# A recommender's two recurrent networks on one core: x turned by VectorE after a round trip through DRAM, gates left in PSUM, the third attention layer one step later

## The chip, the cores and the metric

One of the eight cores of a Trainium2 chip runs the whole program. The metric is the device time of one execution in microseconds, as the median of several runs. Before the change it is 552.78 us (three runs, 552.77 to 553.98).

## What is computed

512 users have 50 recent items each. Per time step an item's 128 features are gathered from a table; a GRU runs over them; every GRU state is scored against the candidate by a three-layer attention net; a second recurrent net (called aug here) runs over the same states with its update gate scaled by the score; a small dense net ends it.

```python
def gru_step(h, x):
    r = sigmoid(x @ W_ir + h @ W_hr + b_r)
    z = sigmoid(x @ W_iz + h @ W_hz + b_z)
    n = tanh(x @ W_in + b_in + r * (h @ W_hn + b_hn))
    return (1 - z) * n + z * h
unit = concat(hs, cand, hs - cand, hs * cand)
att  = sigmoid(prelu(prelu(unit @ W1 + b1) @ W2 + b2) @ W3 + b3)
def aug_step(h, x, s):                   # x = GRU state, s = its score
    r = sigmoid(concat(x, h) @ Wr + br)
    u = s * sigmoid(concat(x, h) @ Wu + bu)
    h_hat = tanh(concat(r * h, x) @ Wh + bh)
    return (1 - u) * h + u * h_hat
# then: dense(concat(user, cand, h_final)) -> batch norm -> prelu, twice, -> dense
```

All states and gates are tiles of 128 features (partitions) by 512 users (columns) in fp32.

## The kernel before

Every engine has one queue written out by hand; a function `step(i, k)` per engine emits its part of time step t = 8i + k, and `run` emits the first steps, a loop of eight steps per pass, and the rest. Semaphores tie the queues together. In step t the GRU works on x(t), and the aug net, which runs `LAG` = 5 steps behind, works on state s = t - 5. Three of every four steps are alike; in the fourth (called step A below: t a multiple of 4) the attention net runs for the four states just finished, and the step after it is called step B.

Products that feed back are made exact by splitting: a tile is split into `x_hi` (rounded to fp32r) and `x_lo` (what is left), and `exact` makes three fp32r matmuls of them. The order in a steady step, engine by engine, before the change:

- TensorE (`steady_step`): recurrent part of r, of n (`ps_nh`), of z; input part of n (`ps_nx`); in step A attention layer 1 (`attention_1`); aug reset gate (`ps_a`, blocks ARX, ARH), aug update gate (`ps_au`, AUX, AUH); in A layer 2; input part of the next r (IR); aug candidate (AHX and AHH, again in `ps_a`, hence a wait on `ar_ready`); input part of the next z (IZ); the transposition of x two steps ahead (`turn_x`, L688: four 128x128 transposes from `rows` into `ps_x`); in A layer 3 (`scores_at_once`).
- ScalarE: `x_hi` (L364), r, `ah_hi` (L402), z, n, `ar`, `au`, `h_hi`, in A the two halves of layer 2's output, `hhat`, in A the score (L378).
- VectorE: `x_lo` (L507), `rhn` (L570), `ah_lo` (L574), `n_pre` (L578), `zh` (L586), in A three operations of layer 1's output (L525, L530, L532), `zn` (L592), `rh` (L599), `h` (L603), `hc` = h * cand (`product`, L545), `h_lo` (L622), in A layer 2's output `o2` (`second_output`, L539), `su` (L633), `keep` (L637), `take` (L641), `ah` (L645). `su` waits for the score of its state, spread over the partitions.
- GpSimd (POOL): gathers the four chunks of x(t + 4) by indirect DMA (L317), after a one-column multiplication `pace` (L348) that waits for `h`.
- SyncE (SP): once per four steps stores the score in DRAM (L284) and reads it back four times, spread over 128 partitions (`score_all`, L288).

Of the kernel before, what the change touches and what calls it, by code (L numbers as in the profile page):

```python
# [31 lines left out]
FIRST = LAG + 1  # L32
# [3 lines left out]
WHOLE = T - LAG  # L36
HALVES = (slice(0, B // 2), slice(B // 2, B))
# [12 lines left out]
def recommender(nc, recent_idx, user_idx, cand_idx, user_emb, cand_emb, recent_emb,  # L50
# [7 lines left out]
    with ExitStack() as ctx:  # L58
# [39 lines left out]
        fix_rows = sb("fix_rows", [P, 2, NC, P])  # L98
        x_hi = sb("x_hi", [P, 2, B], fp32r)
# [43 lines left out]
        pace = sb("pace", [P, 1])  # L143
# [27 lines left out]
        paced = sem("paced")  # L171
# [89 lines left out]
        def _(sp):  # L261
# [18 lines left out]
            for g in range(-(-T // G)):  # L280
# [14 lines left out]
        def _(pool):  # L295
# [42 lines left out]

            def step(i, k):
                t = RING * i + k  # L340
                if (k + 1) % AHEAD == 0 and exists(i, k + 1 + AHEAD):
                    place_indices(i, k + 1 + AHEAD)
                    pool.wait_ge(idx_copied, (RING // AHEAD) * i + (k + 1) // AHEAD + 2)
                if exists(i, k + AHEAD):
                    if not opening(i, k):
                        pool.wait_ge(h_ready, t)
                        count(pool, paced, t - LAG)
                        nc.gpsimd.tensor_tensor(pace[:], identity[:, 0:1], identity[:, 0:1], ALU.mult).then_inc(paced, 1)  # L348
                    elif k == AHEAD:
                        pool.wait_ge(h_ready, 1)  # L350
                    gather(i, k + AHEAD)
# [8 lines left out]
        def _(act):  # L360
            def split_x(i, k):

                act.wait_ge(x_turned, RING * i + k + 1)
                nc.scalar.activation(x_hi[:, k % 2, :], ps_x[:], ACT.Copy).then_inc(x_hi_ready, 1)  # L364
# [22 lines left out]
            def step(i, k):  # L387
# [6 lines left out]
                if not opening(i, k) and exists(i, k + 1):  # L394
                    split_x(i, k + 1)
# [583 lines left out]
```

## Time and profile before

| | before |
|---|---|
| median of the runs | 552.78 us |
| the profiled execution | 552.54 us, span of its instructions 550.7 us |
| TensorE busy | 533.8 us (97%), 2319 matmul instructions |
| VectorE busy | 493.8 us (90%), 827 |
| ScalarE busy | 318.2 us (58%), 504 |
| GpSimd busy | 251.6 us (46%), 269 |
| granted TensorE clock | full in all 40 slices of the span |

Busy time of an engine is the time in which it had an instruction in work. Matmuls overlap each other in the records, so that their durations don't add up to the time; the distance from the start of one to the start of the next is what counts. The chain of waits follows the last instruction back to what released it, step by step.

### The profile page before, as it was taken

The page shows a single profiled execution, that of the slowest core. Times are in us where ns is not written, and L with a number is a line of the kernel's source. Part 1 is how long each engine was busy: PE and PEld are TensorE (multiplying, and loading weights), DVE is VectorE, ACT ScalarE, POOL GpSimd, SP SyncE. Part 2 cuts the span into 40 slices and gives each one's busy share as a digit, 9 for nine tenths or more (in the row PEclk, how much of TensorE's full clock was granted, in tenths as well). Part 3 has the DMA queues.
Part 4 walks back from the last instruction along what each step waited for, and adds up shares of the span by engine and source line. Part 5 has one row for each costly group of instructions (what it writes and reads, how often), then busy time and mean ns, then how long its engine had stood idle before and what let it go on. Part 6 is the DMA issues. An engine that isn't in the chain of part 4 may idle for free.

```text
span 550.7 us, 7427 instructions
## 1 busy us (share of the span) xinstructions
PE 533.8 (97%) x2319; PEld 372.0 (68%) x2319; DVE 493.8 (90%) x827; ACT 318.2 (58%) x504; POOL 251.6 (46%) x269
## 2 busy tenths in 40 slices
PE   5889999999999999999999999999999999999997
PEld 2455676776776776767767766767767767766684
DVE  6579799999999999999999999999999999999666
ACT  1354565665666665666656656656656656665443
POOL 6777855454364463553653644634535545000000
PEclk9999999999999999999999999999999999999999
DMA  5323411423521312322213224223204306002100
GB/s 117 50 51 51 124 24 30 105 23 31 101 26 32 95 29 44 80 33 62 60 35 79 43 31 85 41 27 96 35 22 99 35 19 115 1 0 79 39 1 0
DMA packets 15739, 28.26 MB, mean 51 GB/s; under 512 B 5302, under 2 KB 5687, under 8 KB 15724
## 3 DMA queue, kind: packets, MB, share of 16 engines
q0 software_dynamic: 6656, 13.64, 18.1%
q1 hardware_dynamic: 9068, 14.44, 8.1%
q8 instruction: 7, 0.11, 0.1%
q14 instruction: 8, 0.07, 0.0%
HBM read 27.96 MB, written 0.11 MB: 51 GB/s over the span
## 4 chain that ended last, share of the span: by engine, by line
PE 81%; DVE 11%; issue 3%; ACT 2%; DMA 2%; SPq 0%; DVEq 0%; ACTq 0%
PE ps_a L826 6%; PE ps_a L697 4%; PE ps_z L699 4%; PE ps_z L698 3%; PE ps_z L697 3%; PE ps_au L699 3%; PE ps_au L697 3%; PE ps_au L698 3%; PE ps_a L698 3%; PE ps_a L699 3%; PE ps_x L688 3%; PE ps_att L753 2%; PE ps_r L791 2%; PE ps_a L814 2%; PE ps_r L697 2%
## 5 line engine op out<-in xcount | busy, mean ns | idle before, releaser
L317 POOL DMA_INDIRECT rows<-recent_emb,idx_now x200 | 215.3, 1076 | 54.4 <-issue 47.9
L348 POOL TENSOR_TENSOR pace<-identity 128x1 f32<-128x1 f32 x41 | 23.9, 583 | 152.4 <-DVE h L603 152.4
L414 ACT ACTIVATE n<-n_pre,sm 128x512 f32<-128x512 f32 x50 | 36.2, 724 | 51.9 <-DVE n_pre L578 51.9
L432 ACT ACTIVATE h_hi<-h 128x512 fp32r<-128x512 f32 x50 | 31.6, 632 | 26.2 <-DVE h L603 25.0
L364 ACT ACTIVATE x_hi<-ps_x 128x512 fp32r<-128x512 f32 x50 | 29.6, 593 | 29.3 <-PE ps_x L688 29.3
L826 PE MATMUL ps_a<-rh,w 128*128 128x512 f32 x90 | 45.9, 591 | 0.0
L428 ACT ACTIVATE au<-ps_au,sm 128x512 f32<-128x512 f32 x50 | 34.4, 688 | 18.0 <-PE ps_au L699 17.3
L425 ACT ACTIVATE ar<-ps_a,sm 128x512 f32<-128x512 f32 (+1 forms) x50 | 32.7, 654 | 20.3 <-PE ps_a L814 10.4
L570 DVE SCALAR_TENSOR_TENSOR rhn<-ps_nh,sm,r 128x512 f32<-128x512 f32 x50 | 37.1, 743 | 7.0 <-PE ps_nh L762 4.9
L438 ACT ACTIVATE hhat<-ps_a,sm 128x512 f32<-128x512 f32 x45 | 31.0, 688 | 19.2 <-PE ps_a L826 17.8
L599 DVE TENSOR_TENSOR rh<-ar,ah 128x512 f32<-128x512 f32 (+1 forms) x55 | 35.0, 637 | 7.6 <-ACT ar L425 7.6
L398 ACT ACTIVATE r<-ps_r,bias_r 128x512 f32<-128x512 f32 x50 | 34.2, 683 | 11.7 <-PE ps_r L761 5.4
L592 DVE SCALAR_TENSOR_TENSOR zn<-z,n 128x512 f32<-128x512 f32 x50 | 34.5, 691 | 6.6 <-ACT n L414 6.6
L645 DVE TENSOR_TENSOR ah<-take,keep 128x512 f32<-128x512 f32 (+1 forms) x55 | 34.9, 642 | 4.7
L697 PE MATMUL ps_a<-h_hi,w_hi 128*128 128x512 f32 (+1 forms) x95 | 38.2, 402 | 0.0
L402 ACT ACTIVATE ah_hi<-ah 128x512 fp32r<-128x512 f32 x44 | 27.7, 629 | 18.1 <-DVE ah L645 18.0
L622 DVE TENSOR_TENSOR h_lo<-h,h_hi 128x512 fp32r<-128x512 f32 x50 | 34.6, 691 | 3.1 <-ACT h_hi L432 1.7
L697 PE MATMUL ps_z<-x_hi,w_hi 128*128 128x512 f32 x50 | 37.3, 746 | 0.0
L699 PE MATMUL ps_a<-h_lo,w_hi 128*128 128x512 f32 (+1 forms) x95 | 36.9, 388 | 0.0
L698 PE MATMUL ps_a<-h_hi,w_lo 128*128 128x512 f32 (+1 forms) x95 | 36.9, 388 | 0.0
L545 DVE TENSOR_TENSOR hc<-h,cand_t 128x512 f32<-128x512 f32 x50 | 34.4, 694 | 2.3
L637 DVE SCALAR_TENSOR_TENSOR keep<-su,ah 128x512 f32<-128x512 f32 (+1 forms) x55 | 34.9, 643 | 1.7
(222 smaller groups left out, 1409.6 us busy)
## 6 DMA issues: line engine op xcount, KB each, us to landing
score_all<-score_dram SPq DMA_DIRECT2D x50, 256.0 KB, 3.8
rows<-recent_emb,idx_now POOLq DMA_INDIRECT x200, 3.6
w<-weights SPq DMA_DIRECT2D x1, 512.0 KB, 3.7
w<-weights SPq DMA_DIRECT2D x1, 256.0 KB, 3.5
score_dram<-score SPq DMA_DIRECT2D x13, 8.0 KB
w<-weights SPq DMA_DIRECT2D x1, 192.0 KB, 2.7
idx_raw<-recent_idx SPq DMA_DIRECT2D x1, 100.0 KB, 2.0
w<-att_w SPq DMA_DIRECT2D x1, 64.0 KB, 3.3
```

The lines of the kernel that those rows point to most:

```text
L317: nc.gpsimd.indirect_dma_start(rows[:, k % RING, c, :], None, recent_emb, bass.IndirectOffsetOnAxis(ap=idx_now[:, (k // AHEAD) % 2, k % AH ...
L414: nc.scalar.activation(n[:], n_pre[:], ACT.Tanh, bias=col(IH_N)).then_inc(n_ready, 1)
L570: nc.vector.scalar_tensor_tensor(out=rhn[:], in0=ps_nh[:], scalar=col(HH_N), in1=r[:], op0=ALU.add, op1=ALU.mult).then_inc(rhn_ready, 1)
L592: nc.vector.scalar_tensor_tensor(out=zn[:], in0=z[:], scalar=1.0, in1=n[:], op0=ALU.subtract, op1=ALU.mult).then_inc(zn_ready, 1)
L599: nc.vector.tensor_tensor(rh[:, cols], ar[:, cols], old[:, cols], ALU.mult).then_inc(rh_ready, 1)
L622: nc.vector.tensor_tensor(h_lo[:, slot, :], h[:, slot, :], h_hi[:, slot, :].bitcast(fp32), ALU.subtract).then_inc(h_lo_ready, 1)
L637: nc.vector.scalar_tensor_tensor(out=keep[:, cols], in0=su[:, cols], scalar=1.0, in1=old[:, cols], op0=ALU.subtract, op1=ALU.mult).then_in ...
L645: nc.vector.tensor_tensor(new[:, cols], take[:, cols], keep[:, cols], ALU.subtract).then_inc(ah_ready, 1)
L697: mm(ps[:, cols], w_hi[:, block_, :], hi[:, cols], start=start, stop=False)
L698: mm(ps[:, cols], w_lo[:, block_, :], hi[:, cols], start=False, stop=False)
L699: return mm(ps[:, cols], w_hi[:, block_, :], lo[:, cols], start=False, stop=stop)
L826: mm(ps_a[:], w[:, W_AHH, :], rh[:], start=False, stop=True).then_inc(ah_done, 1)
```

## The change

- x(t) from t = 8 on isn't transposed by TensorE. SP stores the gathered rows in DRAM (`store_x`) and reads them back in four DMAs whose pieces are 32 floats long, so that each 32x32 block stands where its transpose belongs (`square_x`); VectorE then transposes the blocks in place (`turn_x`, two steps ahead, between `keep` and `take`). `x_t` is now in SBUF; `x_hi` is made of it on ScalarE, behind `ah_hi` instead of ahead of r, and `x_lo` on GpSimd.
- `hc` moves from VectorE to GpSimd, one step later. `pace` goes; the gathers stand around the two new operations.
- z, the aug gates and what is made of them (`zn`, `su`, `take`) are written over the gates' own PSUM banks instead of into SBUF. The aug candidate goes into `ps_x`, which is free now. TensorE gets the waits that follow from the longer life of the banks.
- On TensorE n's input part goes ahead of z's recurrent part. `attention_3` moves from the end of step A into step B behind n's recurrent part, and the score on ScalarE between `x_hi` and z. `o2` moves behind the turn of x; `su` moves ahead of `h_lo`, except in step B, where its score is the one just made.
- One step more stands ahead of the loop (`FIRST`), which leaves four loop passes instead of five, with more steps written out behind it.

```diff
-FIRST = LAG + 1
+FIRST = LAG + 2
+TURNED = LAG + 3
+SLOTS = 4
+SQUARE = 32
...
+            def store_x(t):
+                slot = t % SLOTS
+                sp.wait_ge(gathered[t % RING], 16 * NC * (t // RING + 1))
+                if t >= TURNED + SLOTS:
+                    sp.wait_ge(x_turned, t - SLOTS + 1)
+                sp.dma_start(x_dram[slot].rearrange("(c p) d -> p c d", p=P), rows[:, t % RING]).then_inc(x_stored, 16)
+            def square_x(t):
+                slot = t % SLOTS
+                sp.wait_ge(x_stored, 16 * (t - TURNED + 1))
+                source = x_dram[slot].rearrange("(c b) (i d) -> i b c d", b=SQUARE, d=SQUARE)
+                for j in range(P // SQUARE):
+                    sp.dma_start(x_square[SQUARE * j:SQUARE * (j + 1), slot, :].rearrange("b (c d) -> b c d", d=SQUARE),
+                                 source[j]).then_inc(x_squared[slot], 16)
+            for t in range(TURNED - AHEAD, T + LAG):
+                if TURNED <= t + AHEAD < T:
+                    store_x(t + AHEAD)
+                if t % G == 0:
+                    spread_scores(t // G - 1)
+                if TURNED <= t + AHEAD < T:
+                    square_x(t + AHEAD)
...
+            def split_x(i, k):                       # GpSimd
+                pool.wait_ge(x_hi_ready, RING * i + k + 1)
+                nc.gpsimd.tensor_tensor(x_lo[:, k % 2, :], x_t[:, k % 2, :], x_hi[:, k % 2, :].bitcast(fp32), ALU.subtract)
+            def product(i, k):
+                pool.wait_ge(h_lo_ready, RING * i + k + 1)
+                nc.gpsimd.tensor_tensor(hc[:, k % G, :], h[:, k % RING, :], cand_t[:], ALU.mult).then_inc(hc_ready, 1)
...                                                  # GpSimd, one step
+                    gather(i, k + AHEAD, range(0, 2))
+                    product(i, k - 1)
+                    gather(i, k + AHEAD, range(2, 3))
+                    split_x(i, k + 1)
+                    gather(i, k + AHEAD, range(3, NC))
...
+            def turn_x(i, k):                        # VectorE
+                dve.wait_ge(x_squared[k % SLOTS], ...)
+                nc.vector.transpose(x_t[:, k % 2, :], x_square[:, k % SLOTS, :]).then_inc(x_turned, 1)
...
+                input_gate(i, k, ps_nx, W_IN, n_pre_ready, True).then_inc(nx_done, 1)
                 exact(ps_z, W_HZ, hi, lo, False, True).then_inc(z_done, 1)
-                input_gate(i, k, ps_nx, W_IN, n_pre_ready, True).then_inc(nx_done, 1)
...
-                pe.wait_ge(ar_ready, s + 1)
-                exact(ps_a, W_AHX, state_hi, state_lo, True, False)
+                count(pe, hhat_ready, s)
+                exact(ps_x, W_AHX, state_hi, state_lo, True, False)
                 pe.wait_ge(rh_ready, s + 1)
-                mm(ps_a[:], w[:, W_AHH, :], rh[:], start=False, stop=True).then_inc(ah_done, 1)
+                mm(ps_x[:], w[:, W_AHH, :], rh[:], start=False, stop=True).then_inc(ah_done, 1)
                 if exists(i, k + 1):
+                    pe.wait_ge(h_ready, t + 1)
                     input_gate(i, k + 1, ps_z, W_IZ, z_ready, False)
-                if exists(i, k + 2):
-                    pe.wait_ge(x_lo_ready, t + 2)
+                if by_pe(i, k + 2):
+                    pe.wait_ge(hhat_ready, s + 1)
                     turn_x(i, k + 2)
-                if scores_at_once(i, k):
-                    attention_3(i, k - 1)
```

## Rows read from the trace of the kernel before

**Rows 1.** The page's part 1: busy us, share of the span, instructions.
```profile
PE 533.8 (97%) x2319; PEld 372.0 (68%) x2319; DVE 493.8 (90%) x827; ACT 318.2 (58%) x504; POOL 251.6 (46%) x269
```

**Rows 2.** The page's part 4: shares of the span in the chain, by engine.
```profile
PE 81%; DVE 11%; issue 3%; ACT 2%; DMA 2%; SPq 0%; DVEq 0%; ACTq 0%
```

**Rows 3.** The chain in order of time, 290 to 312: start, us, what.
```profile
303.21 0.86 PE ps_a L826 x2
...
304.76 0.44 PE ps_x L688 x4
```

**Rows 4.** Timeline, VectorE, an ordinary step: start, us, line, out<-in [idle before <-releaser].
```profile
301.93 0.68 DVE L603 TENSOR_TENSOR h<-zh,zn 128x512 f32<-128x512 f32 x1
...
303.39 0.69 DVE L622 TENSOR_TENSOR h_lo<-h,h_hi 128x512 fp32r<-128x512 f32 x1
...
305.32 0.69 DVE L641 TENSOR_TENSOR take<-su,hhat 128x512 f32<-128x512 f32 x1
306.11 0.69 DVE L645 TENSOR_TENSOR ah<-take,keep 128x512 f32<-128x512 f32 x1
...
307.98 0.68 DVE L574 TENSOR_TENSOR ah_lo<-ah,ah_hi 128x512 fp32r<-128x512 f32 x1
308.58 0.68 DVE L578 TENSOR_TENSOR n_pre<-ps_nx,rhn 128x512 f32<-128x512 f32 x1
...
310.05 0.69 DVE L592 SCALAR_TENSOR_TENSOR zn<-z,n 128x512 f32<-128x512 f32 x1 [0.19 <-ACT n L414]
...
311.26 0.68 DVE L603 TENSOR_TENSOR h<-zh,zn 128x512 f32<-128x512 f32 x1
```

**Rows 5.** Timeline, ScalarE, the same step.
```profile
306.84 0.63 ACT L402 ACTIVATE ah_hi<-ah 128x512 fp32r<-128x512 f32 x1 [0.21 <-DVE ah L645]
```

**Rows 6.** Timeline, VectorE, a step A.
```profile
287.69 0.68 DVE L586 TENSOR_TENSOR zh<-z,h 128x512 f32<-128x512 f32 x1
...
290.13 0.69 DVE L592 SCALAR_TENSOR_TENSOR zn<-z,n 128x512 f32<-128x512 f32 x1
...
293.95 0.77 DVE L539 SCALAR_TENSOR_TENSOR att_o<-att_n,att_na,att_p 128x512 f32<-128x512 f32 x1 [0.47 <-ACT att_n L385]
```

**Rows 7.** Timeline, VectorE: the same `h` four steps behind the first of rows 4.
```profile
342.09 0.68 DVE L603 TENSOR_TENSOR h<-zh,zn 128x512 f32<-128x512 f32 x1
```

**Rows 8.** Timeline, ScalarE: a score.
```profile
215.82 0.68 ACT L378 ACTIVATE score<-ps_att,sm 4x512 f32<-4x512 f32 x1 [1.47 <-PE ps_att L753]
```

**Rows 9.** Timeline, SyncE: the same score's four spreading DMAs.
```profile
218.23 1.74 SPq L288 DMA_DIRECT2D score_all<-score_dram  x4
```

**Rows 10.** DMA issues by line, 218.1 to 218.5: xcount, KB each, us to landing.
```profile
score_all<-score_dram SPq DMA_DIRECT2D x1, 256.0 KB, 3.1
```

**Rows 11.** The page's part 6: the same DMAs over the whole span, median to landing.
```profile
score_all<-score_dram SPq DMA_DIRECT2D x50, 256.0 KB, 3.8
```

**Rows 12.** Timeline, GpSimd: two executions of the one-column `pace`.
```profile
131.49 0.19 POOL L348 TENSOR_TENSOR pace<-identity 128x1 f32<-128x1 f32 x1 [4.72 <-DVE h L603]
...
302.78 0.62 POOL L348 TENSOR_TENSOR pace<-identity 128x1 f32<-128x1 f32 x1 [5.32 <-DVE h L603]
```

**Rows 13.** Groups by line, GpSimd: busy us, mean ns of one, idle before.
```profile
L317 POOL DMA_INDIRECT rows<-recent_emb,idx_now x200 | 215.3, 1076 | 54.4 <-issue 47.9 <-POOL idx_now L310 0.8
...
L300 POOL TENSOR_SCALAR_AFFINE_SELECT identity<-identity 128x128 f32<-128x128 f32 x1 | 0.3, 292 | 0.2 <-POOL identity L298 0.2
```

**Rows 14.** DMA queues, 8 to 10 us: packets, MB, share of 16 engines.
```profile
q1 hardware_dynamic: 185, 0.01, 5.7%
```

**Rows 15.** DMA queues, 304 to 312 us, a step's gathers.
```profile
q0 software_dynamic: 128, 0.26, 28.7%
```

**Rows 16.** Groups by line and form, VectorE: busy us, mean ns of one, idle before.
```profile
L603 DVE TENSOR_TENSOR h<-zh,zn 128x512 f32<-128x512 f32 x50 | 34.2, 684 | 0.5
L578 DVE TENSOR_TENSOR n_pre<-ps_nx,rhn 128x512 f32<-128x512 f32 x50 | 34.2, 684 | 1.3 <-PE ps_nx L699 0.8
...
L497 DVE TENSOR_TENSOR w_lo<-w,w_hi 128x1024 fp32r<-128x1024 f32 x1 | 1.2, 1226 | 0.0
```

More of the change, by code:

```diff
@@ L170, in recommender @@
         fix_gathered = [sem("user_gathered"), sem("cand_gathered")]
-        paced = sem("paced")
+        x_stored = sem("x_stored")
+        x_squared = [sem(f"x_squared{j}") for j in range(SLOTS)]
         aug_zeroed, table_loaded = map(sem, ("aug_zeroed", "table_loaded"))
@@ L226, in opening, with starts_group, by_pe, homed @@
             return isinstance(i, int) and RING * i + k < LAG
+        def starts_group(i, k):
+            return k % G == 0
+        def by_pe(i, k):
+            return isinstance(i, int) and RING * i + k < TURNED
+        def homed(i, k):
+            return exists(i, k) and not (isinstance(i, int) and RING * i + k == T - 1)
         def first_scores(i, k):
@@ L277, in _, with spread_scores @@
                 sp.dma_start(w3_diag[block_j, j:j + 1], att_w3).then_inc(att_loaded, 16)
-            for g in range(-(-T // G)):
+            def spread_scores(g):
                 sp.wait_ge(score_ready, g + 1)
@@ L343, in step @@
                     pool.wait_ge(idx_copied, (RING // AHEAD) * i + (k + 1) // AHEAD + 2)
+                if exists(i, k - 1) and not opening(i, k - 1):
+                    product(i, k - 1)
                 if exists(i, k + AHEAD):
[L345 to L351, printed above, removed]
+                    gather(i, k + AHEAD, range(2, 3))
+                if exists(i, k + 1) and not by_pe(i, k + 1):
+                    split_x(i, k + 1)
+                if exists(i, k + AHEAD):
+                    gather(i, k + AHEAD, range(3, NC))
                 if opening(i, k) and k == 0:
@@ L393, in step @@
                     nc.scalar.activation(user_t[:], ps_x[:], ACT.Copy).then_inc(fix_copied, 1)
-                if not opening(i, k) and exists(i, k + 1):
-                    split_x(i, k + 1)
                 if gru:
@@ L402, in step @@
                         nc.scalar.activation(ah_hi[:], ah[:, (k - 1 - LAG) % 2, :], ACT.Copy).then_inc(ah_hi_ready, 1)
+                if not opening(i, k) and exists(i, k + 1):
+                    split_x(i, k + 1)
                 if opening(i, k) and k > 0:
@@ L563, in step @@
                     scale_rest()
-                if not opening(i, k) and exists(i, k + 1):
+                if not opening(i, k) and exists(i, k + 1) and by_pe(i, k + 1):
                     split_x(i, k + 1)
@@ L602, in step @@
                     dve.wait_ge(zn_ready, t + 1)
-                    nc.vector.tensor_tensor(h[:, slot, :], zh[:], zn[:], ALU.subtract).then_inc(h_ready, 1)
-                if gru and not opening(i, k):
-                    if k % G == 0:
-                        dve.wait_ge(att1_done, group(i, k))
-                    product(i, k)
+                    nc.vector.tensor_tensor(h[:, slot, :], zh[:], share[:], ALU.subtract).then_inc(h_ready, 1)
+                if gru and aug and not starts_group(i, k - LAG):
+                    scale(i, k)
                 if opening(i, k) and k == 0:
@@ L644, in step @@
                         dve.wait_ge(take_ready, aug_count(s, p))
-                        nc.vector.tensor_tensor(new[:, cols], take[:, cols], keep[:, cols], ALU.subtract).then_inc(ah_ready, 1)
+                        nc.vector.tensor_tensor(new[:, cols], taken[:, cols], keep[:, cols], ALU.subtract).then_inc(ah_ready, 1)
                 if opening(i, k) and k == G:
```

82 lines of the change are left out of this document (55 added, 27 removed).

## The prediction

> **What bounds the kernel now.** I read the busy shares first: TensorE is in work 97% of the span, VectorE 90% [rows 1]. The chain of waits is 81% TensorE and 11% VectorE [rows 2], so the end is set by TensorE, and VectorE is close. The timeline of one ordinary step shows how close: `h` to `h` takes 311.26 - 301.93 = 9.33 us [rows 4], and VectorE waits for nothing in it but 0.19 us for n. Four steps, with the attention work of steps A and B, take 342.09 - 301.93 = 40.16 us [rows 4, 7]. Both engines are full in that period; whichever is relieved, the other decides. So the question is what VectorE needs for four steps after the change.
>
> **TensorE.** In the chain the transposition of x costs 0.44 us a step [rows 3]. It goes for x(8) to x(49), turned in steps 6 to 47: 42 steps, 10.5 periods of four. TensorE alone would then need 40.16 - 4 x 0.44 = 38.40 us for four steps. Its new order (n's input part ahead of z's, layer 3 moved by a few matmuls) issues the same matmuls. Of its new waits, those on `rh`, `ah` and `hhat` of the step before have passed already, since TensorE needed a product of these earlier in the old order too. The one new one is IZ's wait on `h`: behind it stand IZ and the next step's r. `h` starts two VectorE intervals of 0.60 behind `zn` [rows 4], one behind `rh`; the AHH pair, which waits for the same `rh`, holds TensorE 0.86 us [rows 3] in between. I put it at nothing; without that cover it costs at most one interval, 0.60 a step.
>
> **VectorE, an ordinary step.** Out go `x_lo` and `hc`, in comes the turn of x: 13 operations for 14. But the step isn't shortened by the difference of their times alone, because waits that the two removed operations filled come to light. Walked from `ah` to the next `ah`, from the start of one to the start of the next:
> - `ah` to `ah_lo`: `ah_hi` starts 0.73 behind `ah`, takes 0.63 [rows 4, 5], plus 0.03 to hand over (n's end at 310.02 to `zn` at 310.05 is as much): 1.39. Only `rhn` lies between.
> - `ah_lo` to `n_pre` 0.60; `n_pre` to `zn` 1.47, in which n is made; `zn` to `h` 1.21; `h` to `h_lo` 1.46, in which `h_hi` is made and `su` now hides [rows 4].
> - `h_lo` to `keep` and `keep` to the turn: 0.60 each, as between independent operations [rows 4].
> - the turn to `take`: T. No row shows VectorE transposing. Its bounds are the common interval of 0.60 [rows 4] and 1.23, the one operation with twice the columns [rows 16], if it were to make two passes. It reads one operand of 512 columns, so the 512-column duration of 0.68 [rows 16] is nearest: T = 0.68.
> - `take` to `ah` 0.79 [rows 4].
>
> The sum is 1.39 + 0.60 + 1.47 + 1.21 + 1.46 + 0.60 + 0.60 + 0.68 + 0.79 = 8.80 us, against 9.33.
>
> **Steps A and B.** In A three operations of layer 1 stand between `zh` and `zn`: 2.44 us [rows 6], and `n_pre` to `zh` is 0.60, so 3.04 stand where 1.47 did: +1.57. `o2` adds 0.77 behind the turn; its wait of 0.47 for ScalarE [rows 6] is covered there by `keep` and the turn. In B the score is later than before: on ScalarE it now follows `ah_hi` and `x_hi`. From A's `ah`: `ah_hi` done at 1.36, `x_hi` 0.63 more (as `ah_hi`), the score 0.68 [rows 8] to 2.67, the spreading DMA issued 1.73 after the score's end [rows 8, 9] at 4.40, landed 3.1 later [rows 10] at 7.50. `su` of step B can't start before, and `keep`, which needs it, starts 0.79 behind it (as `ah` behind `take`) at 8.29. In an ordinary step `keep` is reached at 1.39 + 0.60 + 1.47 + 1.21 + 1.46 + 0.60 = 6.73. So B loses 1.56 in waiting; behind `su` on VectorE queue `keep`, the turn, `take`, `ah`, and TensorE's ARH of the next step waits for the last. With the median landing of 3.8 [rows 11] it loses 2.26. The score also stands ahead of z on ScalarE, which holds up `zn` in B by up to 0.68; that lies inside the same wait.
>
> **The sum.** Four steps: 4 x 8.80 + 1.57 + 0.77 + 1.56 = 39.10 us. That is above TensorE's 38.40, so VectorE decides. It saves 40.16 - 39.10 = 1.06 a period, over 10.5 periods 11.1 us. The profiled execution took 552.54 us (span 550.7, 1.84 around it), 0.24 below the median of the runs: 552.54 - 11.1 = 541.4. With T from 0.60 to 0.79 (as `take` to `ah`) and the landing from 3.1 to 3.8 a period takes 38.8 to 40.2: 538 to 552.
>
> **GpSimd** loses `pace` and gets two operations of 512 columns. A gather takes (215.3 + 54.4) / 200 = 1.35 us [rows 13], four 5.4. No row shows a wide two-operand operation there. The 128-column selection took 0.292 [rows 13], 2.3 ns a column: one pass over 512 columns 1.17, two passes 2.34. Four gathers and two one-pass operations make 7.7 of the 9.8 us that a step has on average; two-pass ones 10.1. I take one pass, as the selection reads and writes one. The Trainium skill (GPSIMD Engine Reference, section "Elementwise — side-by-side cycle accounting") has 4497 ns for a two-operand operation of 2048 columns, an estimate of 1.12 for 512, which no run here shows; by it the sum stays. VectorE can hold GpSimd up: `pace`, one column, took 0.19 us once and 0.62 while `hc` read two SBUF operands [rows 12], so a clash costs about 0.5. With gates in PSUM only `h_lo`, `ah_lo` and the attention operations read two.
>
> **The way through DRAM.** SP stores x(t + 4) when its gathers have landed, with the score's spreading queued behind in A, and the four reads behind that. Gather, store and read at 3.8 each, the landing of as many KB [rows 11], make 11.4 against the two steps (19.6) until the turn. Behind a spreading the reads are issued 4.40 + 1.74 [rows 9] after A's `ah` and land, with the spreading's 4 ahead, some 14 after it; the turn that needs them is at about 8.8 + 8.3 + 0.6 = 17.7. The reads have 2048 pieces of 128 B a step. On this queue 185 packets, most of them as small (the `w_diag` loads) or smaller, took 5.7% of 16 engines for 2 us [rows 14]: 10 ns each, 1.3 us a step over 16 engines. The upper bound is a gather's 512 B piece: 28.7% of 16 engines for 8 us over 512 pieces [rows 15], 72 ns, which makes 9.2. I take the lower, the nearest in size and queue.
>
> The longer unrolled part and the moved closing transposition I put at nothing: they lie outside the steady steps. What writing `zn`, `su` and `take` into PSUM costs no row shows. I take nothing, since reading PSUM costs nothing [rows 16]; from above I bound it by 0.79 - 0.60 = 0.19 for each, the most by which neighbouring intervals of a step differ with no other engine waited for [rows 4]. For the two on VectorE's path, `zn` and `take`, that is 4 x 0.38 = 1.52 a period, 40.62: 557.4, inside the range.
>
> **Rivals.**
> - *TensorE decides after all*, because the score comes early enough for B not to wait: the 0.44 is all that counts, 4 x 0.44 x 10.5 = 18.5 us, 534.0. For it: the chain is 81% TensorE [rows 2]. Against: the walk of VectorE. 0.09.
> - *Slower: the turn itself.* It stands on VectorE's path in every step, so T counts four times a period. The gain is used up at T = 0.68 + 1.06 / 4 = 0.95; at two passes, 1.23, a period is 41.30, 1.14 longer, 12.0 us in all: 564.5. Against: the reads and writes of any 512-column operation take 0.68 [rows 16]. 0.12.
> - *Slower: gates in PSUM.* `n_pre` reads PSUM and `h` doesn't, and both take 684 ns [rows 16]; what a write costs no row tells. If each of `zn`, `rh`, `h`, `keep`, `take` and `ah` took 0.065 more, a period would take 1.56 more, 40.66: 5.3 us in all, 557.8. The Trainium skill (VectorE: DVE Perf Modes, section on the TRN2 errata) has this rule, 120 cycles ahead of the columns for a PSUM source where SBUF has 58, 62 cycles at 0.96 GHz; for sources the trace disagrees by the two 684s. 0.08.
> - *GpSimd becomes the bound*: two passes and a clash for each operation, 10.1 + 1.0 = 11.1 a step, 44.4 a period: 597. It decides from about 2.35 us an operation, waiting included. 0.05.
> - *The small pieces saturate the DMA engines*: at 72 ns the reads 9.2, the store and the gathers 2.3 each, the spreading 0.8 make 14.6 a step instead of 10.04, 42 x 4.6 = 193: 745. 0.04.
> - *Nothing is left*: the small new waits (`zn` on `zh`, the handover of the score) take the 0.26 a step that is to be gained: 552. 0.06.
>
> **How the numbers follow.** The forecast has 0.56, of which 0.05 lies at its upper edge within 0.3% of no change. 0.3%, 1.7 us, is about what a measurement of this kernel can tell. Faster: 0.51 + 0.09 = 0.60; same: 0.05 + 0.06 = 0.11; slower: 0.12 + 0.08 + 0.05 + 0.04 = 0.29. The range, 531 to 566, leaves out GpSimd, the DMA engines and the outer half of the turn's case, some 0.15, and a little below.
>
> **What would show it.** An ordinary step of 8.8 us from `h` to `h`; TensorE's share below 97% and VectorE's no lower than now; the turn at 0.7; in each step B a wait of `su` for the spreading DMA of about a microsecond; GpSimd's operations at 1.2 and waiting for `h_lo`. I am wrong if the turn waits for `x_squared` or `x_lo` holds up IR, if `su` doesn't wait, or if VectorE's intervals at PSUM tiles differ from 0.60.

## The result and the profile after

| | before | after |
|---|---|---|
| median of the runs | 552.88 us (n = 4) | 548.3 us (547.34 to 548.97, n = 4) |
| the profiled execution | 552.54, span 550.7 | 547.34, span 545.5 |
| GpSimd busy | 251.6 us (46%) | 323.7 us (59%) |
| x transposed in steady steps by | TensorE, 0.44 a step on its path | VectorE, 0.70 |

After to before is 0.9911, 95% interval 0.989 to 0.9932: 4.6 us faster, where the sum had 11.1 (541.4). The engines' busy shares and the chain, from the page of the kernel after:

```profile
PE 523.2 (96%) x2151; PEld 355.1 (65%) x2151; DVE 470.7 (86%) x782; ACT 312.9 (57%) x504; POOL 323.7 (59%) x315
PE 29%; DVE 28%; issue 15%; ACT 10%; DMA 8%; POOL 8%; DVEq 0%; SPq 0%; ACTq 0%
```

TensorE's share of the chain fell from 81% [rows 2] to 29%: no engine decides alone any more. Neither line says where 7 us of the gain went. That comes out when the span is cut at instructions that both kernels have, the starts of `h` and `ah` in the timelines (us; the last `ah` is made in two halves, and the first counts):

| stretch | before | after | difference |
|---|---|---|---|
| start to `h` of step 5 | 59.87 | 59.03 | -0.84 |
| `h` of step 5 to `h` of step 8 | 30.69 | 35.97 | +5.28 |
| `h` of step 8 to `h` of step 49 | 411.73 | 400.02 | -11.71 |
| `h` of step 49 to the last `ah` | 36.33 | 37.36 | +1.03 |
| the last `ah` to the end | 12.08 | 13.12 | +1.04 |

**The steady steps gave what the sum said** (11.1); some 7 us were lost between steps 5 and 8 and at the end. The 0.84 ahead of step 5 isn't shown to be the change's: in the runs below `h` of step 5 starts anywhere from 58.87 to 60.50. An ordinary step, VectorE's timeline after (columns as in [rows 4]):

```profile
309.59 0.68 DVE L682 TENSOR_TENSOR h<-zh,ps_z 128x512 f32<-128x512 f32 x1
310.19 0.69 DVE L618 TENSOR_TENSOR ps_au<-ps_au,score_all 128x512 f32<-128x512 f32 x1
311.04 0.69 DVE L699 TENSOR_TENSOR h_lo<-h,h_hi 128x512 fp32r<-128x512 f32 x1 [0.16 <-ACT h_hi L494]
311.65 0.68 DVE L711 SCALAR_TENSOR_TENSOR keep<-ps_au,ah 128x512 f32<-128x512 f32 x1
312.25 0.70 DVE L611 STREAM_TRANSPOSE x_t<-x_square 128x512 f32<-128x512 f32 x1
312.87 0.67 DVE L720 TENSOR_TENSOR ps_au<-ps_au,hhat 128x512 f32<-128x512 f32 x1
313.64 0.69 DVE L724 TENSOR_TENSOR ah<-ps_au,keep 128x512 f32<-128x512 f32 x1
...
315.04 0.69 DVE L648 TENSOR_TENSOR ah_lo<-ah,ah_hi 128x512 fp32r<-128x512 f32 x1
315.65 0.68 DVE L652 TENSOR_TENSOR n_pre<-ps_nx,rhn 128x512 f32<-128x512 f32 x1
...
317.12 0.70 DVE L670 SCALAR_TENSOR_TENSOR ps_z<-ps_z,n 128x512 f32<-128x512 f32 x1 [0.19 <-ACT n L474]
...
318.33 0.68 DVE L682 TENSOR_TENSOR h<-zh,ps_z 128x512 f32<-128x512 f32 x1
```

From `h` to `h` 8.74 us, where 9.33 stood [rows 4]; the turn takes 0.70 and the next operation starts 0.62 behind it. Over 32 steps (12 to 44) a period of four takes 38.96 on average; before it took 40.15.

**The start.** The chain of waits after, 55 to 67 us (start, us, what):

```profile
55.22 1.31 POOL rows L356
...
56.84 3.37 DMA rows<-recent_emb,idx_now
60.23 0.40 SPq L311
...
60.67 1.99 DMA score_dram<-score
62.69 3.37 DMA score_all<-score_dram
66.08 0.71 DVE ps_au L618
```

SyncE's timeline before, in the same place:

```profile
58.36 0.26 SPq L284 DMA_DIRECT2D score_dram<-score  x1
59.80 1.79 SPq L288 DMA_DIRECT2D score_all<-score_dram  x4
```

ScalarE had made the first score by 57.52 after the change (56.84, 0.68 long) and by 58.33 before, where it was stored at once. After it SP's queue has the store of x(8) (L311) ahead, which waits until GpSimd's last gather of x(8) has landed at 60.2. So the score lies for 3.1 us, is stored at 60.67 and spread from 62.69, and VectorE's `su` (L618) waits 4.91 us for it, with `keep`, `ah` and all that follows behind. While it waits, TensorE runs dry, and its granted clock falls. The stretches 66 to 78 us after (columns: stretch, us, busy us and instructions of PE, PEld, DVE, ACT, POOL, then PEclk, DMA share, GB/s):

```profile
66.00:70.00 4.00, 0.47 (x3) 0.18 (x2) 2.78 (x4) 0.87 (x2) 3.23 (x4) 0.86 1.09 224
70.00:74.00 4.00, 2.76 (x6) 1.75 (x7) 3.52 (x6) 1.94 (x4) 1.96 (x3) 0.50 0.79 129
74.00:78.00 4.00, 4.00 (x13) 2.86 (x13) 3.07 (x6) 1.34 (x3) 0.19 (x1) 0.79 0.37 62
```

0.50 is the lower of its two levels, 1.2 GHz for 2.4. **The end** holds three things. In the last GRU step the gates lie in SBUF again, and GpSimd makes its last `hc`; the timeline after:

```profile
497.07 0.68 DVE L618 TENSOR_TENSOR su<-au,score_all 128x512 f32<-128x512 f32 x1
497.23 1.66 POOL L389 TENSOR_TENSOR hc<-h,cand_t 128x512 f32<-128x512 f32 x1 [8.80 <-DVE h_lo L699]
...
497.79 1.66 DVE L711 SCALAR_TENSOR_TENSOR keep<-su,ah 128x512 f32<-128x512 f32 x1
```

Both took 1.66 us; `keep` takes 0.69 elsewhere, `hc` 1.30. TensorE's attention products then start late:

```profile
499.04 1.06 PE L821 MATMUL ps_att<-h,w_hs 128*32 128x512 f32 x8 [0.27 <-POOL hc L389]
```

That is 4.02 behind `h` of step 49, where it was 3.36 before. TensorE waits 0.27 for the late `hc`. The products ahead end 0.33 later than before, because the transposition of the users' rows, moved behind the wait for `hhat`, starts 2.39 behind `h` instead of 1.43. And behind the last `ah` the clock falls once more (stretches of after, columns as above):

```profile
532.00:534.00 2.00, 1.64 (x6) 1.00 (x5) 1.18 (x4) 0.65 (x1) 0.00 (x0) 0.77 0.02 4
534.00:536.00 2.00, 2.00 (x6) 1.53 (x6) 1.15 (x4) 0.29 (x1) 0.00 (x0) 0.50 0.00 0
```

### The profile page after: what moved, and what is told of

Same layout as the page of the kernel before. It is cut to its first block, busy times and chain, and to the rows that moved or that the text cites. A ratio compares the mean times of both kernels' runs of the same rounds, so it can differ in the third digit from the quotient of the medians.

```text
span 545.5 us, 7313 instructions
## 1 busy us (share of the span) xinstructions
PE 523.2 (96%) x2151; PEld 355.1 (65%) x2151; DVE 470.7 (86%) x782; ACT 312.9 (57%) x504; POOL 323.7 (59%) x315
## 3 DMA queue, kind: packets, MB, share of 16 engines
q1 hardware_dynamic: 119948, 36.47, 29.2%
HBM read 38.97 MB, written 11.12 MB: 92 GB/s over the span
## 4 chain that ended last, share of the span: by engine, by line
PE 29%; DVE 28%; issue 15%; ACT 10%; DMA 8%; POOL 8%; DVEq 0%; SPq 0%; ACTq 0%
POOL rows L356 7%; DMA score_all<-score_dram 5%; DVE ah L724 4%; DVE keep L711 4%; DVE ps_au L720 4%; ACT ah_hi L459 3%; ACT h_hi L494 3%; DVE h L682 3%; DVE n_pre L652 3%; DMA score_dram<-score 2%; PE ps_x L905 2%; ACT n L474 2%; DVE h_lo L699 2%; PE ps_au L778 1%; PE ps_au L777 1%
## 5 line engine op out<-in xcount | busy, mean ns | idle before, releaser
L356 POOL DMA_INDIRECT rows<-recent_emb,idx_now x200 | 198.4, 992 | 48.5 <-issue 38.9
L381 POOL TENSOR_TENSOR x_lo<-x_t,x_hi 128x512 fp32r<-128x512 f32 x42 | 54.3, 1294 | 71.2 <-ACT x_hi L423 71.2
L389 POOL TENSOR_TENSOR hc<-h,cand_t 128x512 f32<-128x512 f32 x45 | 58.8, 1307 | 50.9 <-DVE h_lo L699 49.6
L905 PE MATMUL ps_x<-rh,w 128*128 128x512 f32 x90 | 45.9, 592 | 0.0
L500 ACT ACTIVATE hhat<-ps_x,sm 128x512 f32<-128x512 f32 x45 | 31.1, 690 | 21.1 <-PE ps_x L905 20.5
L474 ACT ACTIVATE n<-n_pre,sm 128x512 f32<-128x512 f32 x50 | 36.1, 721 | 11.7 <-DVE n_pre L652 11.7
L618 DVE TENSOR_TENSOR ps_au<-ps_au,score_all 128x512 f32<-128x512 f32 x44 | 30.5, 693 | 8.5 <-DMA score_all<-score_dram 7.4
L670 DVE SCALAR_TENSOR_TENSOR ps_z<-ps_z,n 128x512 f32<-128x512 f32 x45 | 31.4, 697 | 5.6 <-ACT n L474 4.3
L652 DVE TENSOR_TENSOR n_pre<-ps_nx,rhn 128x512 f32<-128x512 f32 x50 | 34.2, 685 | 0.7
L661 DVE TENSOR_TENSOR zh<-ps_z,h 128x512 f32<-128x512 f32 x45 | 30.8, 684 | 4.6 <-ACT ps_z L471 4.6
L648 DVE TENSOR_TENSOR ah_lo<-ah,ah_hi 128x512 fp32r<-128x512 f32 x44 | 30.5, 692 | 1.7
L678 DVE TENSOR_TENSOR rh<-ps_a,ah 128x512 f32<-128x512 f32 x45 | 30.6, 680 | 1.3 <-ACT ps_a L486 1.3
```

What stands on the lines that cost most here:

```text
L356: nc.gpsimd.indirect_dma_start(rows[:, k % RING, c, :], None, recent_emb, bass.IndirectOffsetOnAxis(ap=idx_now[:, (k // AHEAD) % 2, k % AH ...
L381: nc.gpsimd.tensor_tensor(x_lo[:, k % 2, :], x_t[:, k % 2, :], x_hi[:, k % 2, :].bitcast(fp32), ALU.subtract).then_inc(x_lo_ready, 1)
L389: nc.gpsimd.tensor_tensor(hc[:, k % G, :], h[:, k % RING, :], cand_t[:], ALU.mult).then_inc(hc_ready, 1)
L474: nc.scalar.activation(n[:], n_pre[:], ACT.Tanh, bias=col(IH_N)).then_inc(n_ready, 1)
L652: nc.vector.tensor_tensor(n_pre[:], ps_nx[:], rhn[:], ALU.add).then_inc(n_pre_ready, 1)
L905: mm(ps_x[:], w[:, W_AHH, :], rh[:], start=False, stop=True).then_inc(ah_done, 1)
```

## The experiments

Medians and ratios are to the kernel before on the same chip (552.35 to 553.01). "Period" is the mean of four steps over steps 12 to 44; it is 38.96 in the kernel after and 40.15 before.

**1. The first score goes ahead of the first store (e1_spread_first).** SP's loop only:

```diff
+                if t == TURNED - AHEAD:
+                    spread_scores(0)
                 if TURNED <= t + AHEAD < T:
                     store_x(t + AHEAD)
-                if t % G == 0:
+                if t % G == 0 and t > TURNED - AHEAD:
```

> Only SP's order changes: the first group's score is spread before x(8) is stored, not behind it. Theory Q (the steady steps gain what was forecast, about 1.1 us per four steps, and some 5 us are lost once, in steps 5 and 6, because the first score's spreading is queued on SP behind the store of x(8), which waits for the last gather of x(8); VectorE waits 4.9 us for it and TensorE's clock falls to half): the wait of su in step 5 falls from 4.9 us to about 1.5, the granted clock is full in the slice at 66 to 78 us, time 548.3 - 4.5 = 543.8. Rival D (the loss is spread over the steady steps, and the start only shifts work that is waited for anyway): the first turn of x(8) waits instead, time 548.

Measured 542.78 us (ratio 0.9822, 0.9809 to 0.9835), 5.5 less than after. Period 38.97, as after; step 5 to 8 31.42 instead of 35.97. VectorE's timeline there:

```profile
63.86 0.70 DVE L620 TENSOR_TENSOR ps_au<-ps_au,score_all 128x512 f32<-128x512 f32 x1 [1.23 <-DMA score_all<-score_dram]
...
68.07 0.69 DVE L569 TENSOR_TENSOR x_lo<-ps_x,x_hi 128x512 fp32r<-128x512 f32 x1 [1.18 <-ACT x_hi L425]
```

SP's order is 4.55 us of the 5.28. What is left of it, 0.73, I put down to the second row, which no run took out alone: x(7) is still turned by TensorE, VectorE's `x_lo` stands first in its step, and `x_hi`, now behind `ah_hi` on ScalarE, comes 1.18 too late. (Of the profiled execution's other differences 1.04 is gained at the end, where the clock stayed at 1.00 and the last `ah` to the end took 12.07, and 1.46 is lost ahead of step 5.)

**2. Gates in SBUF again (e2_gates_sbuf).** `z`, `ar`, `au`, `zn`, `su` and `take` each get their old tile; all else as after:

```diff
         def homed(i, k):
-            return exists(i, k) and not (isinstance(i, int) and RING * i + k == T - 1)
+            return False
...
-                    gate, share = (z, zn) if opening(i, k) else (ps_z, ps_z)
+                    gate, share = (z, zn)
```

> The gates and what is made of them (z, ar, au, zn, su, take) go back into SBUF tiles; all else as in the changed kernel. Theory P (VectorE's operations with two SBUF operands and GpSimd's wide operations hold each other up, as the one-column pace did with 0.19 against 0.62 us): GpSimd's two operations rise from 1.30 us to 1.8 or more, and VectorE operations that meet one take up to 1.3 us longer, twice a step: period of four 39.1 + 4 x 1.3 = 44 or more, time about 548 + 55 = 600. Milder, if only GpSimd waits: 1.8 us each, GpSimd stays below the step, 548 to 552. Rival (where the gates lie costs nothing): within 2 us of 548.

Measured 586.63 us (1.0625, 1.0608 to 1.0642), 38 slower than after; period 42.57. The timeline, GpSimd and VectorE:

```profile
323.25 1.29 POOL L389 TENSOR_TENSOR hc<-h,cand_t 128x512 f32<-128x512 f32 x1
323.60 1.49 DVE L618 TENSOR_TENSOR su<-au,score_all 128x512 f32<-128x512 f32 x1 [0.43 <-DMA score_all<-score_dram]
...
329.07 1.29 POOL L381 TENSOR_TENSOR x_lo<-x_t,x_hi 128x512 fp32r<-128x512 f32 x1 [3.13 <-ACT x_hi L423]
329.71 1.20 DVE L661 TENSOR_TENSOR zh<-z,h 128x512 f32<-128x512 f32 x1
```

and its groups by line, 80 to 490 us (busy us, mean ns):

```profile
L661 DVE TENSOR_TENSOR zh<-z,h 128x512 f32<-128x512 f32 x39 | 42.4, 1087 | 3.7 <-ACT z L471 3.7
L720 DVE TENSOR_TENSOR take<-su,hhat 128x512 f32<-128x512 f32 x39 | 38.5, 986 | 0.0
...
L389 POOL TENSOR_TENSOR hc<-h,cand_t 128x512 f32<-128x512 f32 x39 | 60.7, 1557 | 27.6 <-DVE h_lo L699 25.3 <-POOL idx_now L349 0.5
```

Where GpSimd started first, it kept its 1.29, and the VectorE operation with two SBUF operands ended 0.54 to 0.55 behind GpSimd's end: it stood still until then. In 27 of 38 steps of that stretch `keep` or `su`, each with two SBUF operands, had started first, and there `hc` took 1.61 to 1.82. So `hc` rose to 1.56 on the mean, and `x_lo` stayed at 1.29; 1.8 or more was expected for both. With a PSUM operand `zh` and `take` need 684 and 672 ns in the kernel after. So the gates in PSUM are what makes room for GpSimd's operations. The Trainium skill (SBUF — State Buffer, section "Who interferes with whom") has this rule: an operation of VectorE with two SBUF inputs contends with one of GpSimd that reads SBUF, for shared ports that are an exclusive lock, and the order of issue decides who blocks. These rows and the 1.66 of the end agree.

**3. The turn twice (e3_two_turns).** One line, into a tile that nobody reads:

```diff
+                nc.vector.transpose(x_spare[:, k % 2, :], x_square[:, k % SLOTS, :])
                 nc.vector.transpose(x_t[:, k % 2, :], x_square[:, k % SLOTS, :]).then_inc(x_turned, 1)
```

> Each turn of x is made twice on VectorE, the first into a tile that nobody reads. If VectorE's path decides in every steady step: one interval of about 0.61 more in 42 steps, 25.6 us, time 574. If TensorE decides and VectorE has the slack between 39.1 and 38.4 of a period at most the other way round: clearly less, 548 to 560.

Measured 570.82 us (1.0335, 1.032 to 1.0351), 22.5 more, 0.54 for each of 42 turns; period 41.22, 0.57 a step. VectorE's path decides in the steady steps.

**4 and 5. x turned by TensorE again (e4_x_on_pe, e7_x_on_pe_early).** `hc` stays on GpSimd, the gates in PSUM, the third layer late; the candidate goes back into `ps_a`:

```diff
-TURNED = LAG + 3
+TURNED = T
...
-                exact(ps_x, W_AHX, state_hi, state_lo, True, False)
+                exact(ps_a, W_AHX, state_hi, state_lo, True, False)
```

> The way of x through DRAM and VectorE's turn are undone: TensorE transposes every x again, x_lo is made by VectorE from PSUM, the aug candidate is back in its own bank with the reset gate in SBUF. hc stays on GpSimd, z and the update gate stay in PSUM, layer 3 stays in the next step, n's input part stays ahead of z's. Walk of VectorE: x_lo 0.60 more between ah and ah_lo (1.86 instead of 1.39), no turn (0.68 less): 8.6 an ordinary step. TensorE: 40.16 a period less its own waits of about 0.5: 39.7, so TensorE decides, 0.6 a period more than the changed kernel, +6.3, and the start's loss of 4.5 is gone, since SP has only scores: about 550. If moving hc to GpSimd was what gave the gain: 545 or less. If the way through DRAM is the whole gain: 553.

Measured 593.57 us (1.0736, 1.0719 to 1.0752): a miss of 44 us. VectorE's waits, 80 to 530 us (us in total, times, longest):

```profile
DVE x_lo L567 <- ACT x_hi L423: 48.7, 41, 1.3
```

`x_hi` had stayed behind `ah_hi` on ScalarE, where the change puts it; with `x_lo` at the head of VectorE's step this holds up every step by 1.2, as it does once in the kernel after (step 6). In the second kernel `x_hi` is ahead of r again:

> As e4_x_on_pe (x turned by TensorE in every step, no way through DRAM, hc on GpSimd, gates in PSUM, candidate in the bank of the reset gate), but with x_hi on ScalarE ahead of r again, as in the kernel before; VectorE makes x_lo. Theory T (what the turn on VectorE brings is 0.44 a step of TensorE): TensorE decides again with about 39.7 us for four steps, and the time is 548 to 550. Rival (hc's move to GpSimd and the gates in PSUM bring the gain, the way through DRAM nothing): 543 or less. If x_hi's place was not the cause of e4_x_on_pe's miss: still above 580.

Measured 552.62 us (0.9993, 0.9984 to 1.0003): no change against before. Period 40.04, 0.11 under the kernel before, with TensorE in work in all of 300 to 340 us. So taking `hc` off VectorE, the gates in PSUM and the late third layer bring 0.11 a period as long as TensorE turns x; the start loses nothing (30.66), but the clash of the last `hc` with `keep` is there (37.37 from `h` of step 49 to the last `ah`). The gain comes only when x's turn leaves TensorE and `x_lo` leaves VectorE.

**6. The third layer at once (e6_layer3_at_once).** On e1_spread_first, `attention_3` and the score go back to the end of step A:

```diff
+                if scores_at_once(i, k):
+                    attention_3(i, k - 1)
```

> Base is e1_spread_first (542.8 us). The third attention layer and the score go back to the end of step A; o2 stays behind the turn of x. Theory M (moving the third layer is not what brings the gain in the steady steps; the score's way in step B costs up to 0.86 a period, and what the old place costs is TensorE's wait for o2): the wait of su for the spreading in B goes (0.86 to about 0), but TensorE waits for o2 ahead of the next step's r, about 1.2 us in A; together 542.8, up to 5 us to either side. Rival (the move is where the gain comes from): at least 10 us slower than e1_spread_first, 553 or more.

Measured 549.9 us (0.994, 0.9925 to 0.9955), 7.1 more than e1_spread_first: between the two expectations. Period 39.67, 0.70 more. The waits of VectorE and TensorE, 80 to 490 us:

```profile
DVE rhn L652 <- ACT r L461: 14.0, 10, 1.4
...
PE ps_att L840 <- DVE att_o L607: 9.5, 10, 1.0
```

The wait of `su` went, and TensorE's wait for `o2` came, 1.0 in each A, which delays r by 1.4. Behind the turn, `o2` is too late for a third layer in the same step: with `o2` there, the late layer is worth 0.70 of the 1.19 that the period gained.

**7. The score's way shortened (e8_score_path).** On e1_spread_first, ScalarE's order in step B:

```diff
+                if scores_later(i, k) and not first_scores(i, k):
+                    make_score(group(i, k - 2))
                 if not opening(i, k) and exists(i, k + 1):
                     split_x(i, k + 1)
...
+                if late:
+                    update_gate()
```

> Base is e1_spread_first (542.8 us). On ScalarE the score stands ahead of x_hi in step B, and h_hi ahead of the update gate in step B. Theory S (step B is set by the score's way to VectorE): the score, the spreading and its landing come 0.5 to 0.7 us earlier, the wait of su in B falls from 0.86 to about 0.3, the wait of h_lo for h_hi in B from 0.77 to 0.16; 0.5 a period, 10.5 periods, 5 us: 538. Rival (something behind it, the attention layer on TensorE or the turn, is as late): 543, within 1 us of e1_spread_first.

Measured 539.36 us (0.9761, 0.9748 to 0.9775), 3.4 less than e1_spread_first; period 38.67, so `su`'s waits cost 0.3 a period. VectorE in a step B:

```profile
333.56 0.72 DVE L708 TENSOR_TENSOR h_lo<-h,h_hi 128x512 fp32r<-128x512 f32 x1 [0.77 <-ACT h_hi L501]
334.20 0.69 DVE L627 TENSOR_TENSOR ps_au<-ps_au,score_all 128x512 f32<-128x512 f32 x1
```

`su` waits no longer; `h_lo` still waits 0.77, against what was expected: in B nothing stands between `h` and `h_lo`, since `su` is behind it, so that the whole way through ScalarE is open. TensorE is in work in 40.00 of the 40 us from 300 to 340: both engines are full again.

**8. The last gate (e9_last_gate).** On e8_score_path, `au`, `su` and `take` of the last GRU step in the bank of r:

```diff
-                gate, scaled = (ps_au, ps_au) if homed(i, k) else (au, su)
+                gate, scaled = (ps_au, ps_au) if homed(i, k) else (ps_r, ps_r) if exists(i, k) else (au, su)
```

> Base is e8_score_path (539.4 us). In the last GRU step alone, the update gate of AUGRU, su and take, which there lie in SBUF, are put into a PSUM bank that is free by then. Theory P (in that step keep, which reads two SBUF operands, stands still while GpSimd makes the last hc, 1.66 us instead of 0.69): keep falls to 0.69, the last steps begin 0.97 earlier, 538.4. Rival (keep is long for another reason, or the last steps wait for the attention layer anyway): 539.4, within 0.4.

Measured 539.01 us (0.9758, 0.9742 to 0.9773), not to be told from e8_score_path. The timeline:

```profile
489.09 1.29 POOL L391 TENSOR_TENSOR hc<-h,cand_t 128x512 f32<-128x512 f32 x1 [8.80 <-DVE h_lo L708]
...
489.65 0.69 DVE L720 SCALAR_TENSOR_TENSOR keep<-ps_r,ah 128x512 f32<-128x512 f32 x1
```

The clash is gone, `keep` at 0.69 and `hc` at 1.29; but from `h` of step 49 to the last `ah` only 0.21 went (37.37 to 37.16). TensorE has the attention layer's products in front of those that wait for `ah`, and begins them 3.98 us behind `h` here and 4.02 in the kernel after. So the mechanism was right, and 0.21 hangs on it here. But the base hides a part: in e8_score_path's order the aug update gate of this step too stands behind `h_hi`, and TensorE's products that wait for it begin 1.94 behind `h` of step 49, where the kernel after begins them at 1.05. So `hc`, done at 3.51 here, holds up nothing, while in the kernel after TensorE waits 0.27 for the lengthened `hc`. There the clash costs up to 0.21 + 0.27, some 0.5, an estimate that no run tests.

**9 and 10. The clock at the start (e5_keep_clock, e10_clock_longer).** Unused matmuls in the wait of step 6, in the second kernel in its second half too:

```diff
+                if isinstance(i, int) and t == LAG + 1:
+                    pe.wait_ge(score_ready, 1)
+                    for _ in range(4):
+                        mm(ps_att[:], w[:, W_HN, :], cand_t[:], start=True, stop=True)
                 count(pe, ah_hi_ready, s)
```

> Four more matmuls (fp32, 512 columns, into a buffer whose content is not read afterwards) stand on TensorE in step 6 ahead of the pair ARH, so that TensorE has work while VectorE waits for the first spread score; SP's order is as in the changed kernel. Theory C (the half clock after that idle time is a part of the 4.5 us lost by the start of h in step 6): the wait of VectorE stays at about 4.9 us, the granted clock from 66 to 78 us stays near 1.0 where it was .86, .50 and .79, and the time falls by about 1.6 us to 546.7. Rival (the wait alone costs, the clock is hidden beside it): 548.3, within 0.5 us of the changed kernel.

Measured 546.58 us (0.9881, 0.9866 to 0.9897). The time is as theory C had it, but the profiled execution is not: the clock was .83 from 70 to 74 and .75 from 74 to 78, because TensorE ran dry again behind the pair. That run settles nothing.

> As e5_keep_clock (changed kernel, SP's order as there, four unused matmuls in step 6 ahead of the pair ARH), with two more of them between that pair and the matmul that waits for ah_lo, so that TensorE's gap there is filled too. Theory C (the fall of the granted clock after the wait for the first score costs 1.6 to 2 us): the granted clock is 1.00 from 66 to 78 us, h to h in step 6 falls from 15.8 to about 14, and the time is 546.5. Rival (VectorE's wait of 4.9 us alone costs, the matmuls at half speed lie beside it): 548.3, and no shorter step 6 at clock 1.00.

Measured 547.2 us (0.989, 0.9875 to 0.9905). The stretches, as above:

```profile
66.00:70.00 4.00, 4.00 (x12) 1.79 (x10) 2.53 (x4) 0.00 (x0) 3.42 (x4) 1.00 0.81 221
70.00:74.00 4.00, 3.20 (x9) 1.54 (x9) 2.82 (x6) 1.67 (x3) 2.09 (x3) 1.00 1.02 143
74.00:78.00 4.00, 4.00 (x17) 2.92 (x16) 3.65 (x6) 2.92 (x5) 0.00 (x0) 1.00 0.34 85
```

The clock held, and step 6 did not get shorter: from the `ah` before it (69.56) to its `h` (75.98) there are 6.42 us, and 6.42 in the kernel after at half clock (68.41 to 74.83). From `h` to `h` step 6 took 16.47, against 15.79 in the kernel after, since `su` waited 5.58 instead of 4.91 there. Steps 7 and 8 took 19.27 instead of 20.17. So the half clock costs 0.9 us, about half of what theory C said, and one step later.

**11. The squares read twice (e11_read_twice).** The four reads of each x once more into a spare tile:

```diff
+                for j in range(P // SQUARE):
+                    sp.dma_start(x_spare[SQUARE * j:SQUARE * (j + 1), :].rearrange("b (c d) -> b c d", d=SQUARE),
+                                 source[j]).then_inc(x_spared, 16)
```

> The changed kernel with the four reads of the squares made twice for every x from x(8) on, the second time into a spare tile that nobody reads: 2048 more pieces of 128 B a step and four more issues on SP. Theory H (the way through DRAM is hidden; the small pieces cost the DMA engines some 10 ns each): the share of SP's queue rises by some 15 to 20 points, the time stays within 1 us of 548.3. Rival (the small pieces are dear or SP's queue is near its limit): the turn, su or x_hi begin to wait, 553 or more.

Measured 550.1 us (0.9944, 0.9929 to 0.996), 1.8 more, where 1 at most was expected. Period 38.97 and 400.16 from step 8 to 49, 0.14 more than after: in the steady steps the way through DRAM is hidden even twice. In the profiled execution 1.88 lies in steps 5 to 8 (37.85 instead of 35.97). There `su` waits 5.71 instead of 4.91, but the first score has landed (67.08) before the first of the second reads is issued (67.10), so they can't be the cause. Step 7 takes 10.47 instead of 9.50, with the clock at 0.50 from 74 to 78, where it was 0.79. Whether the second reads add to that isn't settled. SP's queue (packets, MB, share of 16 engines):

```profile
q1 hardware_dynamic: 208652, 47.49, 42.7%
```

against 119948 packets and 29.2% in the kernel after: 88704 more for 13.5 points, 0.135 x 547.7 x 16 / 88704 = 13 ns each.

**12. The clock at the end (e12_end_clock).** On e8_score_path, three unused matmuls in the last two waits:

```diff
+            for _ in range(2):
+                mm(ps_att[:, LEFT], w[:, W_DH, :], cand_t[:, LEFT], start=True, stop=True)
             pe.wait_ge(hhat_ready, aug_count(T - 1, 1))
...
+            keep_warm(1)
             for p, (cols, ps) in enumerate(((LEFT, ps_r), (RIGHT, ps_x))):
```

> Base is e8_score_path (539.4 us), whose granted clock falls to .50 for about 3.5 us in the last 15 us, as in the changed kernel. Three more unused matmuls of 256 columns stand on TensorE there: two where it waits for the last candidate half, one where it waits for the last ah. Theory C (the 1.0 us that the changed kernel loses behind the last ah is the half clock, in which the eight matmuls ahead of the second dense layer take 3.58 us instead of 1.89): the granted clock stays at 1.00 to the end, the time from the last ah to the end falls from 13.1 to about 12.1, 538.4. Rival (clock and end come from elsewhere, or the added matmuls hold up the last layers as much): 539.4, within 0.4.

Measured 540.2 us (0.9767, 0.9753 to 0.978): against the expectation not faster. In the profiled execution the clock stayed at 1.00, and from the start of the last `ah` to the issue of the output it was 10.77 us. Over the other profiled executions this time has two values: 10.55 to 10.57 at full clock (before, e1_spread_first, e2_gates_sbuf, e3_two_turns, e7_x_on_pe_early, e9_last_gate), 11.56 to 11.59 where it fell (after, e4_x_on_pe, e5_keep_clock, e6_layer3_at_once, e8_score_path, e10_clock_longer, e11_read_twice). So in this execution the added matmuls themselves seem to cost 0.2. And of this kernel's five runs three had a mean clock of .996 or .997 and took 540.2 to 540.6, two had 1.0 and took 538.6 and 539.0. So the half clock is the 1.04 behind the last `ah`, and what makes it fall there in some executions isn't settled.

## Why the prediction was right and wrong

**Right: the period.** The walk of VectorE gave 8.80 us for an ordinary step; it was 8.74. By its terms: `ah` to `ah_lo` 1.40 (1.39 said), to `n_pre` 0.61 (0.60), to `zn` 1.47, to `h` 1.21 (both as said), to `h_lo` 1.45 (1.46), to `keep` 0.61, to the turn 0.60, T 0.62 (0.68), to `ah` 0.77 (0.79). Four steps were 38.96 for 39.10, and from step 8 to 49 11.71 us went, for 11.1. That VectorE decides and that the turn counts in every step, e3_two_turns shows.

**Partly right: steps A and B.** Between `n_pre` and `zn` in A 3.30 stood for the 3.04 said: two of the three operations of layer 1's output take 0.67 and 0.76 from step 12 to 44, where GpSimd makes a gather beside them, for 0.49 and 0.69 before and in step 48, where it makes none. That the gather is the cause isn't shown. `o2` meets GpSimd's `hc` in each A and takes 0.85 instead of 0.77. For B 1.56 was said, all of it a wait of `su`. The trace has two smaller waits in its place and a third in some periods; VectorE after:

```profile
300.63 0.69 DVE L699 TENSOR_TENSOR h_lo<-h,h_hi 128x512 fp32r<-128x512 f32 x1 [0.77 <-ACT h_hi L494]
...
302.18 0.70 DVE L618 TENSOR_TENSOR ps_au<-ps_au,score_all 128x512 f32<-128x512 f32 x1 [0.86 <-DMA score_all<-score_dram]
```

`h_lo` waits 0.77 instead of 0.16 in each B, `zh` 0.37 for z behind the score, and `su` from nothing to 0.86, with the landing (3.1 to 7.6, median 4.1, where 3.1 was taken). The first two were not in the walk; they happen to make up for the rest.

**Wrong: "The longer unrolled part and the moved closing transposition I put at nothing: they lie outside the steady steps."** This is the step that failed: the sum prices the 10.5 steady periods alone and puts all that lies outside them at nothing. 7.35 us stand there: 5.28 from step 5 to 8 and 2.07 behind step 49. The prediction had both causes of the start in hand. It names SP's queue, with "the score's spreading queued behind in A", and prices it for the steady period, where the gathers have long landed; in the first group GpSimd is still behind with its gathers, and the same order costs 4.55 (e1_spread_first). And it moved `x_hi` behind `ah_hi` for all x, though x(7) is still turned by TensorE with `x_lo` at the head of VectorE's step: with SP's order mended, 0.73 remains there. The half clock, 0.9 of the 4.55, came with the wait. At the end the clock took 1.04. The other 1.03 is in part the moved closing transposition itself: by the timelines it holds up the products ahead of the attention layer by 0.33, the wait for `hc` adds 0.27, and `keep`, which holds up `ah`, 0.2 (the last by e9_last_gate, the other two by no run). Another 0.2 arises at the last `take`, whose second half starts 0.54 behind its first, where it was 0.34; that stays open. No run tests the longer unrolled part by itself. The forecast's error, 548.3 - 541.4 = 6.9, is these 7.35, less 0.6 for the steady steps and 0.84 for the start up to step 5, which scatters by more, plus 1.0 by which the median lies over the profiled execution (547.34).

**The other terms.** TensorE's new wait on `h` and its new order cost nothing that shows: in e8_score_path it is in work in all of 300 to 340. GpSimd's operations took 1.29 to 1.31 where 1.17 was said, a gather with the idle time before it (198.4 + 48.5) / 200 = 1.23 where 1.35 was taken:

```profile
L356 POOL DMA_INDIRECT rows<-recent_emb,idx_now x200 | 198.4, 992 | 48.5 <-issue 38.9
L381 POOL TENSOR_TENSOR x_lo<-x_t,x_hi 128x512 fp32r<-128x512 f32 x42 | 54.3, 1294 | 71.2 <-ACT x_hi L423 71.2
L389 POOL TENSOR_TENSOR hc<-h,cand_t 128x512 f32<-128x512 f32 x45 | 58.8, 1307 | 50.9 <-DVE h_lo L699 49.6
```

The turn waits for `x_squared` in no step from 80 to 490 us. The small pieces cost 13 ns where 10 was said, and are hidden. Writing and reading gates in PSUM cost nothing: `zn`, `rh`, `h`, `keep`, `take` and `ah` took 696, 679, 677, 686, 672 and 692 ns, and 690, 684, 683, 692, 684 and 692 before. So the third rival fell; the rule of the Trainium skill (VectorE: DVE Perf Modes, section on the TRN2 errata) that stood beside it, a longer start for PSUM sources, doesn't show in these rows. One sign failed that the sum doesn't need: VectorE's busy share was to be no lower than 90% and fell to 86%. The walk's own terms, 13 operations for 14 and new waits in B, point down.

**The rivals.** None came true as a whole. The first (TensorE decides, 534.0) is nearly what e8_score_path reaches in the steady steps (period 38.67, where TensorE alone was put at 38.40). "The outer steps lose more than half of the gain" was not among them.

## What to carry to other kernels

When work moves to another queue, walk that queue once through the first and the last passes too, where the producers are still behind and the buffers aren't yet in their steady homes: here one store ahead of one score cost 4.55 us of 11.7. A saving on a full engine counts only to where the next one decides, so walk the next one's order operation by operation, with the waits that the removed work had filled. Before work goes to GpSimd beside VectorE, count the VectorE operations with two SBUF operands around it: with one operand in PSUM they cost nothing, with two this kernel lost 38 us.

## What the runs showed that had not been expected

A VectorE operation that meets a running GpSimd operation, both reading SBUF, waits it out: in the steady steps of e2_gates_sbuf 0.69 became up to 1.82, according to how far the two overlapped. Where VectorE started first (`su` at 497.07, `hc` at 497.23, and 27 times in e2_gates_sbuf) GpSimd was the one that took longer, 1.61 to 1.82 for 1.29. VectorE's transposition of 32x32 blocks of fp32 takes 0.70 us for 128x512, no longer than an operation with two operands. At half clock the matmuls behind the wait of step 6 cost far less than the wait itself (0.9 us against 4.9): that step is set by other engines. The fastest kernel of these runs, 539.0 to 539.4 us, is the change with the first score ahead in SP's queue and the score ahead of `x_hi` on ScalarE, 2.4% under the kernel before.
